# Softmax sums of nine attention steps as four fp32 column tiles, with reciprocals spread by DRAM, in an adaLN transformer block

### Which function is being tuned?

```python
def _L0_attn_ref(x, g_norm, Wq, Wkv, Wout, g_out):      # HEADS 16, DIM_HEAD 128, SCALE 16
    xn = _layernorm(x, g_norm)
    q = xn @ Wq
    kv = xn @ Wkv
    k, v = (kv[..., :DIM_HEAD], kv[..., DIM_HEAD:])
    q = q.reshape(B, N, HEADS, DIM_HEAD).transpose(0, 2, 1, 3)
    q = q * SCALE
    q = _l2norm(q)
    k = _l2norm(k)
    s = jnp.sqrt(SCALE).astype(x.dtype)
    q = q * s
    k = k * s
    sim = jnp.einsum('bhid,bjd->bhij', q, k)
    attn = jax.nn.softmax(sim.astype(jnp.float32), axis=-1).astype(sim.dtype)
    out = jnp.einsum('bhij,bjd->bhid', attn, v)
    out = out.transpose(0, 2, 1, 3).reshape(B, N, HEADS * DIM_HEAD)
    out = out @ Wout
    return _layernorm(out, g_out)
...
    mod = (_silu(L0_c) @ L0_wmod).reshape(L0_c.shape[0], 6, 1, -1)
    sa, ca, ga, sb, cb, gb = (mod[:, 0], mod[:, 1], mod[:, 2], mod[:, 3], mod[:, 4], mod[:, 5])
    ga = (2 * (ga >= 0) - 1) * jnp.maximum(jnp.abs(ga), 0.25)
    gb = (2 * (gb >= 0) - 1) * jnp.maximum(jnp.abs(gb), 0.25)
    h = _layernorm(x, axis=-1) * (1 + ca) + sa
    x = x + ga * _L0_attn_ref(h, L0_attn_g_norm, L0_attn_Wq, L0_attn_Wkv, L0_attn_Wout, L0_attn_g_out)
    h = _layernorm(x, axis=-1) * (1 + cb) + sb
    x = x + gb * _L0_ffn_ref(h, L0_ffn_W_up, L0_ffn_W_down, L0_ffn_W_gate, L0_ffn_W_expert)
    return x
```

### Which lines change?

In steps 6 to 14 the sum of the two halves of exponentials goes to SBUF in fp32 (on a part of the modulation weights that is no longer read) and not to PSUM; it is no longer split. Four fp32 matmuls, one for each head, with a 128 x 32 block of ones and 128 moving columns each, write the sums of the four heads to the four quarters of the partitions of one bank, 128 columns wide. Ln and Exp work on these 128 columns. One row of each quarter (4 x 128 numbers) is stored to DRAM and loaded back to all partitions as 128 x 512; VectorE multiplies by the loaded tile. The tiles for the load are those that the high and low parts of the sums used. SyncE issues the nine pairs of store and load after the last weight loads and ahead of the first stores of the output. The load of the late modulation weights (1 MB) is issued ahead of the second block of the output weights, two warming matmuls near the start are left out, and the order of the streams of all engines is new. Steps 0 to 5 and 15 keep the old sums.

The diff, cut to its core (the streams of the engines are shown in part):

```diff
@@ -36,6 +36,7 @@
 GATE_MIN = 0.25
 WARM = 11
 PLAIN = 3
+TILED = 6
 PRE_LN = 2 * KT + 1
 PRE_ALL = 2 * PRE_LN + 3 * KT
 T_STATS1, T_RES, T_STATS2, T_H = 3, 4, 7, 8
@@ -50,6 +51,8 @@
     wq_v = wq.rearrange("(c p) (g n) -> g p c n", p=P, n=W)
     wo_v = wo.rearrange("(g h p) n -> g p h n", h=GH, p=P)
     wmod_v = wmod.rearrange("(p c) (m n) -> p c m n", c=DC, n=D)
+
+    z_dram = nc.dram_tensor("z_rows", (STEPS, GH, P), F32, kind="Internal").ap()
 
     with ExitStack() as ctx:
         def sb(name, shape, dt=F32):
@@ -113,6 +116,7 @@
         p_h, p_l = sb("p_h", [P, 2, KT, W], F32R), sb("p_l", [P, 2, KT, W], F32R)
         ss_h, ss_l = sb("ss_h", [P, W], F32R), sb("ss_l", [P, W], F32R)
         rden, on = sb("rden", [P, W]), sb("on", [P, 2, W])
+        total, z_tile = wmod_sb[:, 0, 0:2, :].rearrange("p m n -> p (m n)"), wmod_sb[:, 1, 0, 0:P]
         o_h, o_l = sb("o_h", [P, 2, W], F32R), sb("o_l", [P, 2, W], F32R)
 
         est, emv, ew, ers = sb("est", [P, 6]), sb("emv", [P, 2]), sb("ew", [P, 1]), sb("ers", [P, 1])
@@ -160,6 +164,7 @@
         pl_done = [sem("pl0_done"), sem("pl1_done")]
         ss_done, ssh_done, ssl_done, den_done = sem("ss_done"), sem("ssh_done"), sem("ssl_done"), sem("den_done")
         dln_done, rden_done, av_done = sem("dln_done"), sem("rden_done"), sem("av_done")
+        z_in, z_out = [sem("z_in0"), sem("z_in1")], [sem("z_out0"), sem("z_out1")]
         on_done, oh_done, ol_done, out_done = sem("on_done"), sem("oh_done"), sem("ol_done"), sem("out_done")
 
         ln_t, rs_t, rs_last, out_taken = sem("ln_t"), sem("rs_t"), sem("rs_last"), sem("out_taken")
@@ -186,6 +191,15 @@
         def plain_out(i):
             return i < PLAIN or i == END
 
+        def tiled_sums(i):
+            return TILED <= i < END
+
+        def z_loads(i):
+            return (i - TILED) // 2 + 1
+
+        def z_wide(i):
+            return (ss_h, ss_l)[i % 2][:, :].bitcast(F32)
+
         def split_out_before(i):
             return sum(not plain_out(n) for n in range(i))
 
@@ -250,6 +264,13 @@
                 sp.wait_ge(wq_lo, g + 1)
                 sp.wait_ge(qproj_done, g + 1)
                 sp.dma_start(wo_raw(g), wo_v[g]).then_inc(wo_got[g], 16)
+
+            def spread_z(i):
+                sp.wait_ge(rden_done, i + 1)
+                sp.dma_start(z_dram[i], z_tile[::P // GH, :]).then_inc(z_out[i % 2], 16)
+                sp.wait_ge(z_out[i % 2], 16 * z_loads(i))
+                after(sp, on_done, i - 1)
+                sp.dma_start(z_wide(i), z_dram[i].rearrange("h n -> (h n)").partition_broadcast(P)).then_inc(z_in[i % 2], 16)
 
             def load_x0(j):
                 sp.dma_start(xin[:, 0, j, :], x_v[0, :, j, :]).then_inc(x0_in[j], 16)
@@ -271,8 +292,8 @@
             sp.dma_start(late_dram[1, 0:2, :], first_rows[P // 8::P // 4, :]).then_inc(rows_stored, 16)
             sp.wait_ge(rows_stored, 16)
             sp.dma_start(rows1[:, :, :], late_dram[1, 0:2, :].partition_broadcast(P)).then_inc(rows_in, 16)
+            sp.dma_start(wmod_sb[:, :, GA:MODS, :], wmod_v[:, :, GA:MODS, :]).then_inc(late_w_in, 16)
             load_wo(1)
-            sp.dma_start(wmod_sb[:, :, GA:MODS, :], wmod_v[:, :, GA:MODS, :]).then_inc(late_w_in, 16)
 
             load_wo(2)
             load_wo(3)
@@ -288,6 +309,8 @@
             sp.wait_ge(late_stored, 16 * B)
             for b in range(B):
                 sp.dma_start(out_gates[:, b, :, :], late_dram[b, 0:LATE:LATE - 1, :].partition_broadcast(P)).then_inc(late_in[b], 16)
+            for i in range(TILED, END):
+                spread_z(i)
             for t in range(LAST):
                 sp.wait_ge(fin_done, min(2 * (t + 1), 2 * KT + 1))
                 sp.dma_start(out_v[t // KT, t % KT], mlp[:, t % 2, :]).then_inc(out_stored[t], 16)
@@ -306,11 +329,6 @@
 
             def warm(products):
                 pe.wait_ge(fones_done, 1)
-                for _ in range(products):
-                    pe.matmul(ps_x[:, 0:P], fones[:, :], fones[:, :], start=True, stop=True)
-
-            def warm_more(products):
-                pe.wait_ge(row_w_in[0], 16)
                 for _ in range(products):
                     pe.matmul(ps_x[:, 0:P], fones[:, :], fones[:, :], start=True, stop=True)
 
@@ -454,6 +472,13 @@
                 pe.wait_ge(ones_done, 1)
                 pe.matmul(ps_s[:, :], ones[:, :], ss_h[:, :], start=True, stop=False)
                 pe.matmul(ps_s[:, :], ones[:, :], ss_l[:, :], start=False, stop=True).then_inc(den_done, 1)
+
+            def sums_tiled(i):
+                pe.wait_ge(ss_done, i + 1)
+                after(pe, dln_done, i)
+                for h in range(GH):
+                    last = pe.matmul(ps_s[h * P // GH:(h + 1) * P // GH, 0:P], fones[:, 0:P // GH], total[:, h * P:(h + 1) * P], start=True, stop=True)
+                last.then_inc(den_done, 1)
 
             def sums_last():
 
@@ -594,7 +619,6 @@
             warm(WARM)
             first_rows_part(0)
             first_rows_part(1)
-            warm_more(2)
             other_rows()
             turn(0)
             q_first(0)
@@ -611,122 +635,122 @@
             q_first(2)
             scores(1, 1)
             scores(1, 0)
-            attend(0)
-            q_transpose(2)
             sums(0)
             q_first(3)
+            q_transpose(2)
+            attend(0)
             scores(2, 1)
             scores(2, 0)
+            q_transpose(3)
+            sums(1)
+            q_project(4)
             attend(1)
-            sums(1)
-            q_transpose(3)
-            q_project(4)
             out_plain(0)
+            late_rows()
             scores(3, 0)
             scores(3, 1)
-            late_rows()
             sums(2)
+            q_project(5)
             q_transpose(4)
-            q_project(5)
+            out_plain(1)
             attend(2)
-            out_plain(1)
-            x_transpose()
             scores(4, 0)
             scores(4, 1)
...
+            late_turn()
             q_transpose(9)
-            sums(7)
             attend(7)
+            q_project(11)
             q_transpose(10)
-            q_project(11)
+            sums_tiled(8)
             scores(9, 1)
             scores(9, 0)
             out_project(6)
+            q_project(12)
             h_transpose(0)
-            sums(8)
-            out_project(7)
-            q_project(12)
             attend(8)
             scores(10, 0)
             scores(10, 1)
             q_transpose(11)
-            out_project(8)
+            sums_tiled(9)
+            out_project(7)
+            q_project(13)
             up(0)
-            sums(9)
-            attend(9)
-            q_transpose(12)
-            q_project(13)
-            expert(0)
+            sums_tiled(10)
             scores(11, 0)
             scores(11, 1)
-            sums(10)
-            attend(10)
+            q_transpose(12)
+            attend(9)
+            expert(0)
             q_project(14)
             q_transpose(13)
...
@@ -867,6 +891,16 @@
                 after(act, on_done, i)
                 act.activation(rden[:, :], ps_s[:, :], ACT.Ln).then_inc(dln_done, 1)
 
+            def z_ln(i):
+                act.wait_ge(den_done, i + 1)
+                if i > TILED:
+                    act.wait_ge(z_out[(i - 1) % 2], 16 * z_loads(i - 1))
+                act.activation(z_tile[:, :], ps_s[:, 0:P], ACT.Ln).then_inc(dln_done, 1)
+
+            def z_exp(i):
+                act.wait_ge(dln_done, i + 1)
+                act.activation(z_tile[:, :], z_tile[:, :], ACT.Exp, scale=-1.0).then_inc(rden_done, 1)
+
             def sum_exp(i):
                 act.wait_ge(dln_done, i + 1)
                 act.activation(rden[:, :], rden[:, :], ACT.Exp, scale=-1.0).then_inc(rden_done, 1)
...
@@ -1282,19 +1307,26 @@
                 dve.wait_ge(exp_done[1], i + 1)
                 if i == 0:
                     dve.wait_ge(vl_done, KT)
-                after(dve, dln_done, i)
-                dve.tensor_tensor(ps_s[:, :], ps_sim[0][:, :], pr[:, :], ALU.add).then_inc(ss_done, 1)
+                if tiled_sums(i):
+                    after(dve, den_done, i)
+                    dve.tensor_tensor(total[:, :], ps_sim[0][:, :], pr[:, :], ALU.add).then_inc(ss_done, 1)
+                else:
+                    after(dve, dln_done, i)
+                    dve.tensor_tensor(ps_s[:, :], ps_sim[0][:, :], pr[:, :], ALU.add).then_inc(ss_done, 1)
 
             def sum_lo(i):
                 dve.wait_ge(ssh_done, i + 1)
                 sub(ss_l[:, :], ps_s[:, :], ss_h[:, :].bitcast(F32)).then_inc(ssl_done, 1)
 
             def o_norm(i):
-                dve.wait_ge(rden_done, i + 1)
+                if tiled_sums(i):
+                    dve.wait_ge(z_in[i % 2], 16 * z_loads(i))
+                else:
+                    dve.wait_ge(rden_done, i + 1)
                 dve.wait_ge(av_done, i + 1)
                 if plain_out(i):
                     after(dve, out_done, i - 1)
```

(333 more changed lines are left out.)

62 lines of the change are left out of this document (25 added, 37 removed).

### What does the profiler show before the change?

One profiled execution on the slowest core, in us unless ns is written; L12 is line 12 of the kernel. 1 busy time (PEld: TensorE's weight loads), 2 busy tenths in 40 slices (PEclk: granted clock), 3 DMA queues, 4 the chain that ended last, 5 costly groups with the idle time before them and its releaser, 6 DMA issues.

```text
span 143.4 us, 2501 instructions; the slowest of 8 cores (142.3 to 143.4 us)
## 1 busy us (share of the span) xinstructions
PE 136.1 (95%) x730; PEld 110.9 (77%) x730; DVE 112.7 (79%) x249; ACT 110.1 (77%) x251; POOL 56.8 (40%) x65
## 2 busy tenths in 40 slices
PE   7989969999699999999999999999999999999892
PEld 7965545678388878888898898988888988889680
DVE  0668778998868869889897788987979797845773
ACT  3034998989589999999959899868998988960630
POOL 0315789517722024997168304040321705001041
DMA  4886293977583044000000000000000100000012
GB/s 64 234 224 201 70 196 111 79 203 282 195 178 104 6 54 93 0 0 7 2 2 0 0 0 0 5 0 0 0 2 5 37 0 0 0 7 0 0 37 73
DMA packets 7345, 8.86 MB, mean 62 GB/s; under 512 B 1018, under 2 KB 5540, under 8 KB 7332
## 3 DMA queue, kind: packets, MB, share of 16 engines
q1 hardware_dynamic: 6900, 8.64, 24.3%
q10 hardware_dynamic: 432, 0.07, 0.3%
HBM read 8.17 MB, written 0.53 MB: 61 GB/s over the span
## 4 chain that ended last, share of the span: by engine, by line
PE 92%; DVE 4%; issue 2%; ACT 1%; DVEq 0%; ACTq 0%
PE ps_sim L447 5%; PE ps_sim L450 5%; PE ps_sim L448 5%; PE ps_o L486 5%; PE ps_o L485 5%; PE ps_out L501 5%; PE ps_o L489 5%; PE ps_t L428 5%; PE ps_out L514 4%; PE ps_q L303 4%; PE ps_out L519 4%; PE ps_out L515 4%; PE ps_q L304 4%; PE ps_q L305 4%; PE ps_q L406 4%; PE ps_x L310 3%
## 5 line engine op out<-in xcount | busy, mean ns | idle before, releaser
L1596 POOL TENSOR_TENSOR p_l<-pr,p_h 128x512 fp32r<-128x512 f32 x15 | 19.5, 1300 | 42.2 <-ACT p_h L858 42.2
L447 PE MATMUL ps_sim<-q_h,k_h 128*128 128x512 f32 x32 | 14.0, 438 | 1.1 <-DVE k_l L1111 1.1
L1263 DVE TENSOR_TENSOR qn<-ps_q,rq 128x512 f32<-128x512 f32 x16 | 11.0, 688 | 2.7 <-ACT rq L837 2.6
L1286 DVE TENSOR_TENSOR ps_s<-ps_sim,pr 128x512 f32<-128x512 f32 x15 | 10.4, 693 | 2.9 <-ACT pr L857 1.3
L1258 DVE TENSOR_REDUCE qsum<-sq 128x4 f32<-128x512 f32 x16 | 10.9, 682 | 2.3 <-ACT sq L827 1.9
L450 PE MATMUL ps_sim<-q_l,k_h 128*128 128x512 f32 x32 | 12.7, 396 | 0.0
L448 PE MATMUL ps_sim<-q_h,k_l 128*128 128x512 f32 x32 | 12.6, 393 | 0.0
L1111 DVE TENSOR_TENSOR p_l<-ps_sim,p_h 128x512 fp32r<-128x512 f32 x16 | 10.9, 684 | 1.7 <-ACT ps_sim L850 1.6
L485 PE MATMUL ps_o<-p_h,v_h 128*128 128x512 f32 x30 | 12.1, 405 | 0.0
L1111 DVE TENSOR_TENSOR q_l<-ps_t,q_h 128x512 fp32r<-128x512 f32 x16 | 10.9, 683 | 1.5 <-ACT q_h L742 1.5
L827 ACT ACTIVATE sq<-ps_q 128x512 f32<-128x512 f32 x16 | 9.6, 602 | 3.1 <-PE ps_q L305 1.4
(11 more groups left out here) (242 smaller groups left out, 398.0 us busy)
## 6 DMA issues: line engine op xcount, KB each, us to landing
w_in<-wo SPq DMA_DIRECT2D x4, 512.0 KB, 7.2
w_in<-wq SPq DMA_DIRECT2D x3, 512.0 KB, 6.8
wmod_sb<-wmod SPq DMA_DIRECT2D x1, 1024.0 KB, 13.8
wmod_sb<-wmod SPq DMA_DIRECT2D x2, 256.0 KB, 4.7
w_in<-wq SPq DMA_DIRECT2D x2, 256.0 KB, 5.9
out_gates<-late_rows SPq DMA_DIRECT2D x2, 256.0 KB, 4.8
out<-mlp SPq DMA_DIRECT2D x3, 128.0 KB, 1.8
xin<-x SPq DMA_DIRECT2D x2, 128.0 KB, 3.9
```

The lines of the kernel that those rows point to most:

```text
L447: pe.matmul(ps_sim[c][:, :], k_h[:, b, key], q_h[:, :], start=True, stop=False)
L1263: dve.tensor_tensor(qn[:, :, :], ps_q[:, :].rearrange(heads4, h=GH), rq[:, :].unsqueeze(2).to_broadcast([P, GH, DH]), ALU.mult).then_inc(q ...
L1596: return pool.tensor_tensor(o, a, b, ALU.subtract)
```

### What were the times without the change?

| | |
|---|---|
| median of 3 runs | 146.06 us (145.25 to 146.1) |
| profiled execution, its own time | 145.28 us |
| its span | 143.4 us (cores: 142.3 to 143.4) |
| TensorE (PE) busy | 136.1 us, 95% |
| VectorE (DVE) busy | 112.7 us, 79% |
| ScalarE (ACT) busy | 110.1 us, 77% |
| GpSimd (POOL) busy | 56.8 us, 40% |
| chain that ended last | PE 92%, DVE 4%, issue 2%, ACT 1% |

### What happened to the run time?

The kernel now needs 2.1% more time.

The changed kernel takes 149.57 us (median of 4 runs, 148.46 to 151.34) against 146.08 us for the kernel before (median of 4 runs, 145.25 to 148.05): a ratio of 1.0208 with a 95% interval of 1.0138 to 1.0279. It is slower by about 2%, where 143.9 us had been forecast. Medians here take all runs, and ratios leave out those in which some core was slowed down, so a ratio is not quite the quotient of two medians. The profiled execution took 151.34 us; the other three took 148.46 to 149.67. In it core 6 waited 2.27 us for its first modulation weights, then ran at a lower granted clock for a while (0.73 on average between 10 and 20 us, between the levels of 1.2 and 2.4 GHz), and came to its first scores at 24.19 us, 5 us after the other cores. It ended last for that reason.

A forecast was written before the change was run, and what follows sets the result against it. TensorE (PE) was taken as the bound from 60 to 125 us. 146.06 - 1.2 - 0.25 - 0.9 + 0.7 gave 144.4, and some 0.5 us of closed gaps 143.9 us, range 141.3 to 147.0.

The forecast's parts named there:

- two warming matmuls: Near the start: leaving them out removes about 0.5 us, of which perhaps half survives, counted as 0.25 us of gain.
- the weights' wait: Ahead of the late rows: PE's wait of 1.09 us shrinks as their weights land sooner, counted as 0.9 us of gain.
- the round trip: From sums to next attention product: chain of about 9 us against 10 to 14 of PE work, 8.5 in last steps; 0.7 us charged.
- the column tiles: Sums on PE: 0.35 us against 0.48 for the old pair, 0.13 us gained at each of nine steps, 1.2 in all.
- the new order: PE before 40 us: emptier ACT and DVE streams may also close other small gaps, some 0.5 us gained.
- the strongest way to the other side: Each load lands 2 us too late, VectorE holds up the q work, PE idles 0.5 us or more a step: 148.5 us.

### Why was the prediction wrong?

The forecast was 143.9 us with a range up to 147.0, and the kernel took 149.57. What bounds the kernel was read rightly: PE is busy without a gap from 60 to 125 us in the kernel before, so relief of ScalarE and VectorE buys nothing. (They have 7.5 and 9.2 us free in that stretch, not 8 to 9 each.) ScalarE's busy time fell from 110.1 to 101.0 us and the time rose. The forecast summed five terms on that ground. Those of the start, two warming matmuls and the weights' wait, came out about right together. Those of the round trip, the column tiles and the new order failed. Against the kernel before, the round trip is the largest loss, 2.4 us. Of the 5.7 us by which the forecast missed, it makes about 1.7, and tiles and order make about 2.0 each.

**Main cause: the round trip through DRAM.** The forecast charged 0.7 us for it; it costs about 2.4 us. With the nine stores and loads left out and all else kept, the kernel took 147.21 us against 149.57 (1.5 us by the ratios, 1.0103 and 1.0208 to the kernel before); with the old pair in place of the tiles, leaving them out took it from 148.94 to 146.03. The step that failed was to compare the length of the chain with the PE work in between once, with one figure for a load, as if all cores were alike. That comparison holds on some cores: on cores 3, 6 and 7 the loads land in 3.0 to 3.4 us, and their time from the second batch's k and v to the last down projection is 85.7 us, with or without the round trip. But the loads of the same kernel took up to 5.3 us on core 5, whose time for that stretch was 87.7 us, and the metric is the slowest of eight. The PE work behind the sums left no reserve for 2 us more: one load that landed 5.3 us after its issue left PE idle for 1.11 us. A late load also makes the next one late: ScalarE runs in order, the Exp of the next step stood behind a copy of the attention output that waited for the multiplication, and so the next store went out 2.7 us later on core 5 (114.73) than on core 7 (112.01), though the sums before it were only 0.7 us later. The forecast had named late loads as the strongest way to the other side, with 148.5 us, and gave all slower outcomes together a chance of 0.15. The way was right in kind, but it took each load to be late, with half a microsecond of idle PE at every step. In the profiled execution VectorE waits for only one to three of the nine loads on a core, 1.3 to 2.4 us for one on average, and the one long idle time of PE behind them is that of 1.11 us on core 5. That its 148.5 lies near the measured 149.57 is in part luck, as it had tiles and order with the wrong sign.

The Trainium skill, DMA: Bandwidth & Descriptors, section "Anatomy of one DMA — SWDGE (gpsimd) path", gives a fixed part of about 2.0 us and bytes over 436 GB/s for a DMA issued by GpSimd. The loads here are issued by SyncE. Carried over to them, this makes an estimate of 2.6 us for 256 KB; the traces here have 3.0 at best and 5.3 at worst. The same page, section "Latency and other measured facts", puts HBM's latency at 0.2 us on average and 2 us at high load. The 2.3 us between the quickest and the slowest load here are of that size, but no run here varied the load on HBM, so the reason for the uneven landings stays open.

**The column tiles: wrong sign.** The forecast took 0.35 us for the four fp32 tiles of a step against 0.48 for the old pair and so 1.2 us less in all. They cost 0.56 us against 0.47: 0.09 before the first of them starts, 0.35 for their eight instructions, and 0.12 more than usual for the first fp32r matmul behind them. With neither round trip nor tiles the stretch from the second batch to the end took 84.9 us, with the tiles and no round trip 85.7, 0.8 us more; the times of these two kernels, 146.03 and 147.21 us, are 1.2 apart. The price per instruction was scaled down by columns from a block twice as wide (0.0625 us for 256 columns), and it fell only to 0.044 for 128; and the 0.09 us before the first tile were left out. Against the forecast this term is off by 2.0 us.

**The start: right in sum.** 1.15 us were forecast for leaving out two warming matmuls and for the late weights that are loaded sooner. Those two edits alone, in the old order, took 145.01 us against 145.93, 0.92 less. Most of it, 0.9 us, had been put down to the wait for the weights, as if every core had it. But that wait stood only on cores 3 and 5 of the profiled execution before, and core 2, which had started later, ended with them at 143.4 us without it. No run here made one edit without the other, so what each gave stays open, and that the sum came out is in part luck.

**The new order: wrong sign.** The forecast counted 0.5 us of gain from gaps that emptier streams would close. PE's time from the first scores to the second batch is 35.3 us in the old order and 36.3 in the new, on every undisturbed core; one part is the sums of step 0, which now stand right behind the scores of step 1 and start 0.53 us after the matmul before them, where the pace is 0.23. Behind that, with tiles and round trip both gone, 84.9 us stand against 84.4. Putting the old order back up to step 5 brought the first stage back to 35.3 us but not the kernel's time (ratio 1.0032, before it 1.0028), since 0.4 us came back at the seam and the rest is within the scatter of the runs. Another pair of kernels shows the cost in time. The changed kernel with neither round trip nor tiles took 146.03 us, and the kernel before with only the two edits of the start 145.01; besides the order, only the lighter work of ScalarE and VectorE sets them apart. So the order costs 1.0 us by the medians, 1.4 by the ratios (1.0028 against 0.9932) and 1.5 by the stages. Which moves cost it is open but for step 0.

The sum with measured terms is 146.1 - 0.9 (start) + 1.5 (order, from the stages) + 0.8 (tiles, from the stages) + 2.4 (round trip) = 149.9, against 149.57 measured. The order can't simply be left out, either: the whole change in the old order took 178.72 us in its one run, with VectorE waiting 39.0 us for the nine loads on the slowest core.

### What carries over to other kernels?

A transfer that enters a dependent chain on several cores is to be priced at its slowest landing on any core, and the reserve behind it read for that; a median landing says little where the slowest core sets the time. Before PE work is traded for a DMA round trip, count what an fp32 block costs from the start of the matmul before to the second matmul behind it, not its columns. An operation that a later round trip needs should stand ahead of those that wait for the present one in an in-order engine, or one late load delays the next.

### What did the runs show of the hardware that was not expected?

- Loads of 256 KB, all of the same kind, landed after 3.0 to 3.4 us on some cores and up to 5.3 us on another in one execution, while the core's DMA engines were busy for about a quarter of the time (core 5: share 0.26 from 60 to 100 us and 0.20 from 100 to 130, the last figure but one of these rows):

```profile
60.00:100.00 40.00, 40.00 (x253) 32.90 (x253) 29.86 (x56) 31.19 (x75) 16.86 (x16) 1.00 0.26 46
100.00:130.00 30.00, 28.68 (x189) 22.73 (x188) 21.94 (x45) 17.96 (x46) 5.57 (x7) 1.00 0.20 39
```

- fp32 instructions in four column tiles started 0.044 us apart at 128 columns (0.35 us for the 8 of a step's sums) and 0.0625 apart at 256 (1.00 us for the 16 of the late rows), so half the columns saved only 30%.
- In the whole change in the old order, where PE was idle again and again, the granted clock fell from its upper level (2.4 GHz) towards the lower (1.2) in parts of the run: to 0.86 between 88 and 100 us on core 5, with PE busy for 8.49 of the 12 us. The mean was 0.942 on core 5 and 0.95 to 0.97 on the others, against 0.996 or more in the kernel before.
